# Layer-norm sums broadcast from f32 in place of bf16, and output stores on two queues

**Profile.** The page is one execution under the profiler, slowest core; times in us unless marked ns, Lnnn a source line. Parts: engine busy times, 40 slices in busy tenths (PEclk is TensorE's granted clock), DMA queues, the critical chain, the costliest instruction groups (busy, mean ns, idle before and its releaser), DMA issues.

```text
span 1560.8 us, 17776 instructions; the slowest of 8 cores (1538.9 to 1560.8 us)
## 1 busy us (share of the span) xinstructions
PE 961.4 (62%) x6428; PEld 633.9 (41%) x6428; DVE 772.5 (49%) x938; ACT 284.6 (18%) x492; POOL 303.6 (19%) x244
## 2 busy tenths in 40 slices
PE   0000009999999989777000199989998840872870
PEld 0000006666666656444000066556665520651650
DVE  2669991222222222333499944434444356543577
ACT  1221111111110110110221134311111120321340
POOL 0066640000000000000287401000000000244100
PEclk9999999999999999889555599989999975876895
DMA  6421204666666677999522299979999933432315
GB/s 137 135 81 55 66 13 104 120 116 123 134 126 131 122 137 106 164 158 147 96 83 70 71 259 248 256 186 168 170 183 160 172 102 104 113 110 94 101 63 215
DMA packets 57111, 202.72 MB, mean 130 GB/s; under 512 B 7872, under 2 KB 7872, under 8 KB 54976
## 3 DMA queue, kind: packets, MB, share of 16 engines
q0 software_dynamic: 20736, 75.51, 31.1%
q1 hardware_dynamic: 31680, 109.27, 25.2%
q10 hardware_dynamic: 4608, 16.81, 3.6%
HBM read 226.70 MB, written 33.59 MB: 167 GB/s over the span
## 4 chain that ended last, share of the span: by engine, by line
PE 32%; DVE 23%; DMA 21%; issue 7%; DVEq 7%; ACT 3%; POOLq 3%; POOL 1%; SPq 1%; ACTq 1%
PE ps L266 32%; DMA xc<-xT 8%; DVE m L439 7%; DVEq L163 7%; DMA wts<-w_t 6%; DMA s_sl<-xT 5%; DVE s_sl L434 3%; POOLq L163 3%; DVE S L362 1%; DVE S L360 1%; DMA xc<-x2s 1%; DVE w_t L635 1%; DMA xc<-x1s 1%; DVE x3f L853 1%; DVE tern_scr L631 1%
## 5 line engine op out<-in xcount | busy, mean ns | idle before, releaser
L266 PE MATMUL ps<-m,wsl 128*128 128x342 bf16 (+1 forms) x6400 | 953.2, 312 | 416.7 <-DVE m L444 290.7
L266 PEld LDWEIGHTS ps<-m,wsl 128*128 128x128 bf16 x6400 | 630.4, 100 | 740.3 <-issue 428.0
L518 DVE TENSOR_TENSOR rl_scr<-ps,s_sl 128x342 f32<-128x342 f32 x48 | 24.7, 515 | 252.7 <-PE ps L266 249.3
L416 POOL TENSOR_TENSOR hc<-xc,alpha 128x1026 f32<-128x1026 f32 x32 | 94.1, 2941 | 159.5 <-DVE beta L324 87.5
L420 POOL TENSOR_TENSOR hc<-hc,beta 128x1026 f32<-128x1026 f32 x32 | 93.5, 2922 | 4.5
L709 DVE TENSOR_TENSOR rl_scr<-ps,r_sl 128x342 f32<-128x342 f32 x48 | 24.4, 509 | 107.2 <-DMA s_sl<-xT 59.1
L423 ACT ACTIVATE hc<-hc,t_b,t_g 128x1026 f32<-128x1026 f32 x32 | 39.8, 1242 | 195.8 <-POOL hc L420 195.8
L291 PE MATMUL ps<-Sb,ones_bf 128*128 128x342 bf16 x9 | 3.0, 476 | 105.9 <-DVE S2b L282 105.9
L360 DVE TENSOR_TENSOR S<-S,hc 128x1026 f32<-128x1026 f32 x30 | 36.8, 1228 | 51.8 <-ACT sq L589 26.1
L578 DVE TENSOR_TENSOR hc<-ps,xc 128x342 f32<-128x342 f32 x48 | 21.7, 507 | 79.4 <-DMA xc<-xT 63.1
L434 DVE TENSOR_TENSOR s_sl<-hc 128x1025 f32<-128x1025 f32 x32 | 46.3, 1446 | 22.3 <-ACT hc L428 19.5
(11 more groups left out here) (82 smaller groups left out, 716.0 us busy)
## 6 DMA issues: line engine op xcount, KB each, us to landing
xc<-xT SPq DMA_DIRECT2D x48, 513.0 KB, 3.6
xc<-x1s SPq DMA_DIRECT2D x32, 513.0 KB, 8.2
hcpre<-wt_ffn SPq DMA_DIRECT2D x32, 512.0 KB, 5.1
wfst<-wt_ffn SPq DMA_DIRECT2D x16, 1024.0 KB, 10.1
wsl<-wts POOLq DMA_DIRECT2D x32, 512.0 KB, 3.9
x1s<-hc ACTq DMA_DIRECT2D x16, 513.0 KB, 17.3
s_sl<-xT SPq DMA_DIRECT2D x16, 513.0 KB, 18.0
x2s<-hc ACTq DMA_DIRECT2D x16, 513.0 KB, 11.7
```

Of the source, the lines that this page charges most:

```text
L266: ins = t.matmul(ps[st * 3 + n][:, 0:w], lhs_t[:, b, k, :], rhs_t[:, k, c0:c0 + w], start=(k == 0), stop=(k == CH - 1))
L416: op("gpsimd", lambda g, b=b, bh=bh: g.tensor_mul(hc[:, bh, :], xc[:, b, :], alpha[:, :]))
```

**Timings so far.**

| what | value |
|---|---|
| median of 2 runs | 1562.81 us (1557.75 to 1567.87) |
| the profiled execution, its own time | 1562.34 us |
| its span on the slowest core | 1560.8 us |
| spans of the 8 cores | 1538.9 to 1560.8 us |
| TensorE matmul busy | 961.4 us (62%) |
| VectorE busy | 772.5 us (49%) |
| ScalarE busy | 284.6 us (18%) |
| GpSimd busy | 303.6 us (19%) |
| chain that ended last, by engine | PE 32%, DVE 23%, DMA 21%, issue 7%, DVEq 7% |

**Reference program.**

```python
# x: (4, 2048, 2048) f32; all weights 2048 x 2048 f32
def ln(x):                      # over the last axis, eps 1e-5
    m = mean(x); v = var(x); return (x - m) / sqrt(v + eps)
def attn(x):                    # shift(h): h moved by one token
    h  = ln(x) * g1 + b1; hp = shift(h)
    r  = sigmoid(lerp(h, hp, mur) @ Wr.T)
    k  = lerp(h, hp, muk) @ Wk.T;  v = lerp(h, hp, muv) @ Wv.T
    ek = exp(u + k)
    x  = x + (r * ek * v / (ek + 1e-8)) @ Wout.T
    h2 = ln(x) * g2 + b2; h2p = shift(h2)
    r2 = sigmoid(lerp(h2, h2p, cmur) @ cWr.T)
    k2 = square(relu(lerp(h2, h2p, cmuk) @ cWk.T))
    return x + r2 * (k2 @ cWv.T)
def ffn(x):                     # ternary weight
    scale = mean(abs(W)); w = clip(round(W / (scale + 1e-10)), -1, 1) * scale
    return x @ w.T + bias
x = ln(x + attn(x))
out = ln(x + ffn(x))
```

**Change tried.** The bf16 copies `Sb` and `S2b` of the two sums, and the bf16 ones, are removed. The matmuls with ones read `S`, `S2` and `ones` in f32 and wait for the last addition into the sums instead of for the copy. The small buffers `absacc` and `absacc1` get memory of their own. The 16 output stores alternate between the queues of SyncE and ScalarE and count on four semaphores; a store waits for the one four before it.

```diff
--- before.py
+++ after.py
@@ -111,14 +111,11 @@
     vec = {v: alloc(f"t_{v}", [128, CH], F32) for v in VECS}
     ush = alloc("ush", [128, CH], F32)
     ones = alloc("ones", [128, 128], F32)
-    ones_bf = alloc("ones_bf", [128, 128], BF16)
-    Sb = at("Sb", [128, T], BF16, offs["r_sl"])
-    S2b = at("S2b", [128, T], BF16, offs["r_sl"] + 2080)
     mask = alloc("maskt", [128, 2], F32)
     theta = alloc("theta", [128, 1], F32)
     scale_t = alloc("scale_t", [128, 1], F32)
-    absacc = at("absacc", [128, 32], F32, offs["beta"])
-    absacc1 = at("absacc1", [128, 1], F32, offs["beta"] + 128)
+    absacc = alloc("absacc", [128, 32], F32)
+    absacc1 = alloc("absacc1", [128, 1], F32)
     assert off <= nc.sbuf_top - 32, f"SBUF overflow: {off} > {nc.sbuf_top}"
 
     ps = [nc.alloc_psum_tensor(f"ps{i}", [128, NW], F32) for i in range(6)]
@@ -137,7 +134,7 @@
     p_wf = PairCtr(nc, "p_wf")
     p_s1 = PairCtr(nc, "p_s1")
     p_s2 = PairCtr(nc, "p_s2")
-    p_o = PairCtr(nc, "p_o")
+    p_o = PairCtr(nc, "p_o", 4)
     p_wt = PairCtr(nc, "p_wt")
 
     E = {k: [] for k in ("sync", "scalar", "vector", "tensor", "gpsimd")}
@@ -275,24 +272,19 @@
         last_ev_for_set[st] = ticket
 
     def emit_ln_bcast(ui, fold_ticket):
-        waitt("vector", fold_ticket)
-        drain("vector")
-        op("vector", lambda v: v.tensor_copy(Sb[:, :], S[:, :]))
-        cast_tk = s_v.bump()
-        op("vector", lambda v: v.tensor_copy(
-            S2b[:, :], S2[:, :]).then_inc(s_v.h, 1))
         waitt("tensor", last_ev_for_set[0])
         waitt("tensor", last_ev_for_set[1])
-        wait("tensor", s_v, cast_tk)
+        waitt("tensor", fold_ticket)
+        base = mm_cum[ui] - 6
 
         def f(t):
-            for i, srcT in enumerate((Sb, S2b)):
+            for i, srcT in enumerate((S, S2)):
                 for n in range(NN):
-                    t.matmul(ps[i * 3 + n][:, :], ones_bf[:, :],
+                    t.matmul(ps[i * 3 + n][:, :], ones[:, :],
                              srcT[:, n * NW:(n + 1) * NW],
                              start=True, stop=True).then_inc(s_mm.h, 1)
         op("tensor", f)
-        return mm_cum[ui] - 6
+        return base
 
     def emit_stats_math(ui, bc_base):
         for n in range(NN):
@@ -337,7 +329,6 @@
     op("sync", lambda e: e.dma_start(out=mask[:, :], in_=mask_d).then_inc(s_x.h, 16))
     vecs_done = s_x.n
 
-    op("vector", lambda v: v.memset(ones_bf[:, :], 1.0))
     M_ones = s_v.bump()
     op("vector", lambda v: v.memset(ones[:, :], 1.0).then_inc(s_v.h, 1))
     wait("vector", s_x, vecs_done)
@@ -767,27 +758,19 @@
     waitt("scalar", M_theta_v)
 
     def emit_lnh_bcast(ui, hcols, fold_ticket):
-        waitt("vector", fold_ticket)
-        drain("vector")
-        a0 = hcols[0][0]
-        aw = hcols[-1][0] + hcols[-1][1] - a0
-        op("vector", lambda v, a0=a0, aw=aw: v.tensor_copy(
-            Sb[:, a0:a0 + aw], S[:, a0:a0 + aw]))
-        cast_tk = s_v.bump()
-        op("vector", lambda v, a0=a0, aw=aw: v.tensor_copy(
-            S2b[:, a0:a0 + aw], S2[:, a0:a0 + aw]).then_inc(s_v.h, 1))
         waitt("tensor", last_ev_for_set[0])
         waitt("tensor", last_ev_for_set[1])
-        wait("tensor", s_v, cast_tk)
+        waitt("tensor", fold_ticket)
+        base = mm_cum[ui] - 4
 
         def f(t, hcols=hcols):
-            for ii, srcT in enumerate((Sb, S2b)):
+            for ii, srcT in enumerate((S, S2)):
                 for n, (c0, w) in enumerate(hcols):
-                    t.matmul(ps[ii * 2 + n][:, 0:w], ones_bf[:, :],
+                    t.matmul(ps[ii * 2 + n][:, 0:w], ones[:, :],
                              srcT[:, c0:c0 + w],
                              start=True, stop=True).then_inc(s_mm.h, 1)
         op("tensor", f)
-        return mm_cum[ui] - 4
+        return base
 
     def emit_stats_math_h(ui, bc_base, hcols):
         for n, (c0, w) in enumerate(hcols):
@@ -925,14 +908,17 @@
         op("vector", lambda v, bb=bb, i=i: v.tensor_add(
             x3f[:, i, 513:T], s_sl[:, bb, 513:T],
             beta[:, 513:T]).then_inc(s_v.h, 1))
-        wait("sync", s_v, apply0_tk[i])
-        wait("sync", s_v, ov)
+        oq = "sync" if i % 2 == 0 else "scalar"
+        wait(oq, s_v, apply0_tk[i])
+        wait(oq, s_v, ov)
+        if i >= 4:
+            waitt(oq, out_tks[i - 4])
         tko = p_o.issue(i)
         out_tks.append(tko)
-        op("sync", lambda e, i=i, h=tko[0]: e.dma_start(
+        op(oq, lambda e, i=i, h=tko[0]: e.dma_start(
             out=outT[i], in_=x3f[:, i, 2:T]).then_inc(h, 16))
-    waitt("sync", out_tks[CH - 2])
-    waitt("sync", out_tks[CH - 1])
+    for j in range(CH - 4, CH):
+        waitt("sync", out_tks[j])
 
     with nc.Block() as block:
         @block.sync
```

**Estimate beforehand.** The prediction saw the change act in five serial broadcast stretches and the last 26 us; three full and two half broadcasts gave +8 to +14 us, stores and buffers nothing, shaded to about +7: 1569 us, range 1558 to 1579.

**Outcome.** Run time stayed within half a per cent, up by 0.41%.

| | before | after |
|---|---|---|
| median of all runs | 1560.19 us (42 runs) | 1567.32 us (43 runs) |
| ratio of the comparable runs | | 1.0041, 95% interval 1.0028 to 1.0054 |
| span of the profiled execution, slowest core | 1560.8 us | 1560.5 us |
| TensorE matmul busy | 961.4 us | 968.1 us |
| VectorE busy | 772.5 us | 769.2 us |

The change made the kernel slower by 0.41%, which is 6.4 us of 1560, with an interval of 4.4 to 8.4 us. The medians also hold runs in which one die was disturbed; the ratio leaves these out. The two profiled spans are equal, and that says nothing against the ratio: in one execution the stretch from the second norm to the third alone took 499.6 to 510.4 us on the eight cores of the kernel before, a spread larger than the whole effect. The places that the change touches must be compared by themselves.

The account below looks back on a forecast made before the run.

Parts of the forecast that it names:

- an f32 matmul takes four times bf16's time, 1.1 us: Broadcast matmuls with ones: two records per f32 matmul, each with columns at half bf16's rate, so 1.1 us against 0.27.
- The allowance for exposed weight loads: Broadcast matmuls with ones: f32 weight loads left exposed could raise a matmul from 1.1 us to up to 1.5 us.
- The rival that an f32 record runs as fast as bf16: Broadcasts: f32 passes run columns about as fast as bf16, only the casts' 5.5 us go, giving 1558 us; no separate chance.
- the fourth matmul ends 3.2 to 4.7 us later: Full-width broadcast: the fourth matmul, which the first statistics need, ends after 4.5 to 6 us instead of some 1.3 us.
- the copies save 1.3 us in a full broadcast and 0.8 us in a half: Between last addition and first matmul: removing the bf16 casts saves 1.3 us per full-width broadcast, about 0.8 per half, 5.5 in all.
- a half costs 1 to 1.8 us more: Each of the two half-width broadcasts: slower f32 matmuls less the saved casts cost about 1 to 1.8 us more.
- two queues bring about nothing: Output stores at the end: they keep VectorE's pace, 16 in 23.63 us, so a second queue brings about nothing.
- The shading: Sum of the broadcasts: +8 to +14 us lowered to about +7, as not every broadcast lies fully on the slowest core's path.
- the cost of a full broadcast: Each of the three full-width broadcasts: slower f32 matmuls less the saved casts cost 2 to 3.4 us more.

**Why the prediction was right, and where its terms were off.**

The main cause of the 0.41% is that an f32 matmul of 342 columns takes 1.14 us where bf16 takes 0.27, in stretches where the next stage waits for it. With the bf16 broadcasts and copies replaced by f32 matmuls and nothing else changed, the kernel took 1.0049 times as long (1.0019 to 1.0078), and the gap between the last addition into the sums and the first alpha grew by 6.6 us over the five broadcasts. With the copies left out and the matmuls still bf16, reading the upper two bytes of each f32 sum in place, the kernel took 0.9946 times as long (0.9926 to 0.9965). Those two runs split the 6.6 us: the f32 matmuls cost 14.0 us, and the copies that went had held the path for 7.4 us.

- The forecast was 1569 us, about 7 us slower; measured was 1567.32 us, 6.4 us slower by the ratio. Direction and size were right, the size in part by luck, as the last point says.
- The step "an f32 matmul takes four times bf16's time, 1.1 us" was right at the clock at which a burst begins, the 1.2 GHz level. It came from a one-column f32 matmul that left two records with long weight loads; that each record runs its columns at half bf16's rate was assumed, since one column cannot show it. With 342 columns the records came 0.57 us apart, so half the rate was right. The allowance for exposed weight loads, which raised a matmul to as much as 1.5 us, was not needed: a load took 0.34 us and a new record still began every 0.57. The rival that an f32 record runs as fast as bf16 and the kernel drops to 1558 us falls with it. The Trainium skill (FP8 and Floating Point Precision, TensorE Precision Notes) says that true FP32 makes four passes through the array. The trace agrees in time, 1.14 against 0.27 us, though it shows two records a matmul and not four.
- The step "the fourth matmul ends 3.2 to 4.7 us later" was right, near its lower end: with the copies gone in both cases, f32 made the full-width gap 3.3 us longer than bf16 (1.67 against 4.96 us). Even where the pace did not rise before the fourth matmul the gap was 5.27 us, 3.6 us longer; the upper part of the range came from the allowance for weight loads. The mean was lower still because the clock often rises within the burst, which the forecast left out: in the third norm of the changed kernel core 0 had a gap of 4.40 us, core 2 one of 5.27.
- The step "the copies save 1.3 us in a full broadcast and 0.8 us in a half" was a little low for the full ones (1.45 us by the run without copies), near for the first half (0.91 us) and wrong for the last one: 2.10 us. There the copies queued behind two VectorE operations of 0.69 us. The step "a half costs 1 to 1.8 us more" therefore held for the first half (+1.32 us) and had the wrong sign for the last (-0.18 us).
- The step "two queues bring about nothing" was right. With the split stores and the moved buffers alone the gaps were the same as before, and so were the 24.85 us from the last statistics to the last addition; the ratio was 1.0019 (0.9996 to 1.0041). VectorE makes a chunk in 1.55 us, and the one queue of the kernel before issued its 16 stores at that pace, in 23.63 us. In the whole change that stretch took 25.22 us; the cause of the 0.37 us more stays open.
- The terms as written add up to +8 to +14 us, and the forecast shaded them to +7 because not every broadcast might lie on the path. No run bears that reason out: the five gaps of the changed kernel add up to 6.4 us more, as much as the kernel lost, and with every f32 matmul issued twice they grew by another 15.5 us while the time grew by 16.6 us (roughly 7 to 27). The shading was right by luck; what was too large was the cost of a full broadcast (2 to 3.4 us against 1.65 to 1.86) and of the last half (1 to 1.8 us against -0.18).

**What to carry to other kernels.**

Where TensorE waits for VectorE and VectorE then waits for TensorE, price both sides of a type change: a copy to bf16 of 128x1026 took 0.7 us here, and each f32 matmul that the next step waited for took 0.87 us more than bf16 at the lower clock. Removing two copies saved 1.45 us, and four slower matmuls before the first alpha cost 3.3 us. Reading the upper halves of the f32 sums as bf16 in place removed the copies and kept the pace (0.9946), at the price of truncated sums. Look at what stands ahead of the removed instruction in its own queue, too; in one of five places that was worth more than the copy.

**What the runs showed that was not expected.**

The mean granted clock fell from 0.876 to 0.834 on the slowest core, and yet the weight matmuls were not slower (a mean of 312 ns before, 309 after). These are stretches of the kernel before, then of the kernel after: us, busy us and count of PE, PEld, DVE, ACT and POOL, then the granted clock, DMA share and GB/s.

```profile
120.00:160.00 40.00, 0.00 (x0) 0.00 (x0) 39.17 (x32) 7.69 (x10) 26.55 (x10) 1.00 0.20 66
...
236.00:242.00 6.00, 5.20 (x19) 2.81 (x20) 0.34 (x2) 0.00 (x0) 0.00 (x0) 1.00 0.52 175
...
248.00:254.00 6.00, 6.00 (x43) 3.97 (x42) 0.00 (x0) 1.38 (x5) 0.00 (x0) 1.00 0.55 90
```

```profile
120.00:160.00 40.00, 0.00 (x0) 0.00 (x0) 39.34 (x31) 7.51 (x10) 27.63 (x10) 0.50 0.17 56
...
236.00:242.00 6.00, 1.60 (x6) 0.89 (x7) 3.93 (x6) 0.00 (x0) 0.00 (x0) 0.50 0.11 10
```

Before, the record says full clock from the start of the run, but at 236 us 19 matmuls took 5.20 us, 0.27 us each, the same pace as after at a recorded 0.50 (1.60 / 6 = 0.27). Only later, at 248 us, do they take 0.14 us (6.00 / 43). So the early 1.00 was not the clock that TensorE ran at; it was 1.2 GHz, and the 2.4 GHz level came later. After the change the burst of 6.29 us in the first norm is followed by a recorded 0.50, and some 150 us of an idle engine are then booked at 0.50 instead of 1.00; 150 x 0.5 / 1560 = 0.048, about the 0.042 by which the mean fell. It is the burst: with f32 matmuls alone the cores' means were 0.826 to 0.836, with the stores alone 0.877 to 0.887, with bf16 matmuls and no copies 0.875 to 0.882. The Trainium skill (TensorE: Matmul & The Clock Gate, Seeing it yourself) warns that clock events in a trace have been unreliable and should be cross-checked; the trace agrees, the record being 1.00 at a pace of 0.27 us.

Within one f32 burst the pace can double. The third norm of the kernel after, on core 0, weight loads and then the clock over the same time:

```profile
1260.26 0.34 PEld L283 LDWEIGHTS ps<-S,ones 128*128 128x128 f32 x1 [0.23 <-issue]
1260.83 0.34 PEld L283 LDWEIGHTS ps<-S,ones 128*128 128x128 f32 x1 [0.23 <-issue]
1261.40 1.65 PEld L283 LDWEIGHTS ps<-S,ones 128*128 128x128 f32 x6 [0.23 <-issue]
```

```profile
1258.00:1260.00 2.00, 1.58 (x3) 1.15 (x4) 0.27 (x1) 0.00 (x0) 0.00 (x0) 0.50 0.19 21
1260.00:1262.00 2.00, 2.00 (x6) 1.10 (x6) 0.00 (x0) 0.46 (x1) 0.00 (x0) 0.64 0.68 221
1262.00:1264.00 2.00, 1.60 (x6) 0.75 (x4) 0.51 (x1) 0.74 (x1) 0.00 (x0) 1.00 0.06 22
```

The loads are 0.57 us apart until 1261.40, and then six of them fit into 1.65 us, as the granted clock goes from 0.50 to 1.00.
